# Cross-attention values step with V as the stationary operand, probabilities scaled ahead of the turn, and two tails in one block

**Profile.** One profiled execution on the slowest core, in us unless ns is written; L12 is line 12 of the kernel. 1 busy time (PEld: TensorE's weight loads), 2 busy tenths in 40 slices (PEclk: granted clock), 3 DMA queues, 4 the chain that ended last, 5 costly groups with the idle time before them and its releaser, 6 DMA issues. The chain is left out here.

```text
span 2243.0 us, 33933 instructions
## 1 busy us (share of the span) xinstructions
PE 2172.1 (97%) x11044; PEld 1546.4 (69%) x11044; DVE 1308.7 (58%) x4451; ACT 700.5 (31%) x1989; POOL 209.0 (9%) x230
## 2 busy tenths in 40 slices
PE   7999999999999999999999999999899999879998
PEld 5777677777767777776767777776566666465665
DVE  4736446473644647374554747364557777667885
ACT  2333233233333323233332423333223232212222
POOL 0000000000000000000000000000133333223332
PEclk9999999999999999999999999999899999979999
DMA  7100000010000000000000101011010000000000
GB/s 276 29 20 26 19 22 28 22 28 13 28 22 22 28 13 28 22 28 22 22 19 22 28 22 28 19 32 63 3 41 1 1 0 0 29 1 20 15 19 24
DMA packets 44344, 62.16 MB, mean 28 GB/s; under 512 B 4481, under 2 KB 40001, under 8 KB 43394
## 3 DMA queue, kind: packets, MB, share of 16 engines
q1 hardware_dynamic: 44290, 61.45, 8.6%
HBM read 54.00 MB, written 4.29 MB: 26 GB/s over the span
## 5 line engine op out<-in xcount | busy, mean ns | idle before, releaser
L315 PE MATMUL psLane<-hid,WkT 128*128 128x289 f32 x1536 | 407.5, 410 | 0.0
L322 PE MATMUL psLane<-WvT,hid 128*128 128x384 f32 x1024 | 352.0, 489 | 0.0
L315 PEld LDWEIGHTS psLane<-hid,WkT 128*128 128x128 f32 x1536 | 282.2, 189 | 78.2
L501 ACT ACTIVATE probs<-psLane,nmax 128x289 f32<-128x289 f32 x256 | 126.0, 497 | 455.8 <-DVE nmax L603 455.8
L322 PEld LDWEIGHTS psLane<-WvT,hid 128*128 128x128 f32 x1024 | 188.0, 190 | 112.6
L469 ACT ACTIVATE KT<-psLane 96x289 f32<-96x289 f32 (+2 forms) x384 | 155.5, 405 | 190.3 <-PE psLane L315 188.1
L615 DVE TENSOR_TENSOR O<-psLane,rinv 128x384 f32<-128x384 f32 x64 | 35.7, 558 | 271.1 <-PE psLane L355 248.8
L641 DVE MAX8 top<-work 128x8 f32<-128x257 f32 x512 | 180.3, 415 | 2.7
L305 PE MATMUL psLane<-xnT,WqT 128*128 128x128 f32 x1536 | 178.1, 276 | 0.0
L305 PEld LDWEIGHTS psLane<-xnT,WqT 128*128 128x128 f32 x1536 | 174.0, 192 | 1.7
L381 PE MATMUL psLane<-WoT,OT 128*128 128x512 f32 x384 | 170.2, 600 | 1.4 <-DVE OT L621 1.4
(11 more groups left out here) (185 smaller groups left out, 3248.5 us busy)
## 6 DMA issues: line engine op xcount, KB each, us to landing
hid<-in_ctxT SPq DMA_DIRECT2D x64, 514.0 KB, 3.8
y<-X SPq DMA_DIRECT2D x16, 256.0 KB, 2.1
X<-in_x SPq DMA_DIRECT2D x1, 3840.0 KB, 14.2
WqT<-in_WqT SPq DMA_DIRECT2D x4, 768.0 KB, 11.3
WoT<-in_WoT SPq DMA_DIRECT2D x1, 3072.0 KB, 21.0
Vtail<-Vlat SPq DMA_DIRECT2D x64, 48.0 KB
w_qkv<-in_w_qkv SPq DMA_DIRECT2D x2, 1536.0 KB, 6.4
w_ffn<-in_w_ffn SPq DMA_DIRECT2D x2, 1024.0 KB, 8.5
```

What stands on the lines that cost most here:

```text
L315: mm = pe.matmul(out[:, 0:S], WkT[:, c, P * k:P * k + P], hid[:, j, c, :], start=(c == 0), stop=(c == DC - 1))
L322: mm = pe.matmul(out[:, 0:KW], hid[:, j, c, P * s:P * s + P], WvT[:, c, :], start=(c == 0), stop=(c == DC - 1))
L501: act.activation(probs[:, g, :], psS[:, g % 2, 0:S], ACT.Exp, bias=nmax[:, g:g + 1], scale=XSCALE, accum_out=rsum[:, j % 2, g:g + 1]).then ...
```

**Starting point.**

| what | value |
|---|---|
| median of 3 runs | 2243.41 us (2241.38 to 2246.32) |
| span of the profiled execution | 2243.0 us |
| PE busy | 2172.1 us, 97% |
| PEld busy | 1546.4 us, 69% |
| DVE busy | 1308.7 us, 58% |
| ACT busy | 700.5 us, 31% |
| POOL busy | 209.0 us, 9% |

**Computes.**

```python
x = x + _L0_xattn_ref(_layernorm(x, axis=-1), ctx_4096, L0_xattn_Wq, L0_xattn_Wk, L0_xattn_Wv, L0_xattn_Wo)
...
        hidden = jnp.concatenate([context, latents], axis=1)
        s_len = hidden.shape[1]
        q = (latents @ Wq.T).reshape(b, q_len, H, HD)
        k = (hidden @ Wk.T).reshape(b, s_len, KV, HD)
        v = (hidden @ Wv.T).reshape(b, s_len, KV, HD)
        q = q.transpose(0, 2, 1, 3).reshape(b, KV, G, q_len, HD)
        ...
        scores = jnp.einsum('bkgqd,bksd->bkgqs', q, k) * scale
        attn = jax.nn.softmax(scores.astype(jnp.float32), axis=-1).astype(q.dtype)
        out = jnp.einsum('bkgqs,bksd->bkgqd', attn, v)
        out = out.reshape(b, H, q_len, HD).transpose(0, 2, 1, 3).reshape(b, q_len, H * HD)
        return out @ Wo.T
```

**Change tried.** The values product takes V (128 keys x 96) as the stationary operand and the turned probabilities (128 keys x 128 rows) as the moving one, so that its output comes out as 96 x 128, already turned; the transposes of the output go, and DVE copies it to `OT` in six parts. The division by the row sums can no longer be done on the output, since a row is now a column; DVE multiplies the probabilities ahead of their turn. The 33-key tails of two heads are put side by side and turned as one block of 66; the tail of V stands in a block of 66 x 192 for each pair, with zeros off its diagonal blocks, and its loads become ten DMAs in place of five. The rows of `WoT` are laid out to match.

```diff
-        Vtail = sb("Vtail", [TAIL, TB, KW])
+        Vtail = sb("Vtail", [PAIR, TB, 2, 2 * HD])
         probs = sb("probs", [P, KVH, S])
-        probsT = sb("probsT", [P, 2, 3, P])
-        O = sb("O", [P, KW])
+        tails = sb("tails", [P, 2, 2, TAIL])
+        probsT = sb("probsT", [P, 2, 2, P])
+        tailsT = sb("tailsT", [PAIR, 2, P])
...
             def turn_probs(t, j, g):
                 at = 4 * (TB * t + j) + g
-                pe.wait_ge(exp_done, at + 1)
+                pe.wait_ge(scaled, at + 1)
                 wait(pe, pt_evac, at - 1)
-                for k, (lo, hi) in enumerate(((0, P), (P, 2 * P), (2 * P, S))):
-                    mm = pe.transpose(psPT[0:hi - lo, g % 2, P * k:P * k + P], probs[:, g, lo:hi], ident[:])
+                for k in range(2):
+                    mm = pe.transpose(psPT[:, g % 2, P * k:P * k + P], probs[:, g, P * k:P * k + P], ident[:])
+                if g % 2:
+                    mm = pe.transpose(psPT[0:PAIR, 1, 2 * P:3 * P], tails[:, g // 2].rearrange("p g n -> p (g n)"), ident[:])
                 mm.then_inc(pt_filled, 1)
...
-                out = psO[:, HD * g:HD * g + HD]
-                cols = slice(HD * g, HD * g + HD)
-                pe.matmul(out, probsT[:, g % 2, 0, :], V[:, j % 2, 0, cols], start=True, stop=False)
-                pe.matmul(out, probsT[:, g % 2, 1, :], V[:, j % 2, 1, cols], start=False, stop=False)
-                pe.matmul(out, probsT[0:TAIL, g % 2, 2, :], Vtail[:, j, cols],
+                out = psO[0:HD, P * g:P * g + P]
+                cols, own = slice(HD * g, HD * g + HD), slice(HD * (g % 2), HD * (g % 2) + HD)
+                pe.matmul(out, V[:, j % 2, 0, cols], probsT[:, g % 2, 0, :], start=True, stop=False)
+                pe.matmul(out, V[:, j % 2, 1, cols], probsT[:, g % 2, 1, :], start=False, stop=False)
+                if g % 2 == 0:
+                    pe.wait_ge(pt_evac, 4 * b + g + 2)
+                pe.matmul(out, Vtail[:, j, g // 2, own], tailsT[:, g // 2, :],
                           start=False, stop=True).then_inc(av_done, 1)
...
-            def turn_out(t, j):
...
-                for k in range(NKT):
-                    mm = pe.transpose(psM[:, P * k:P * k + P], O[:, P * k:P * k + P], ident[:])
-                mm.then_inc(m_filled, 1)
...
                     else:
                         v_part(t, j, 1)
-                        turn_out(t, j - 1)
+                        next_turn() if last else xt(t + 1)
                     turn_probs(t, j, 0)
                     turn_probs(t, j, 1)
-                    if j == TB - 1:
-                        next_turn() if last else xt(t + 1)
                     scores(t, j, 1)
...
+            def scale(t, j, h):
+
+                b = TB * t + j
+                pair = slice(2 * h, 2 * h + 2)
+                dve.wait_ge(exp_done, 4 * b + 2 * h + 2)
+                wait(dve, scaled, 4 * b + 2 * h - 2)
+                dve.reciprocal(rinv[:, pair], rsum[:, j % 2, pair]).then_inc(recip_done, 1)
+                wait(dve, pt_filled, 4 * b + 2 * h - 2)
+                dve.wait_ge(recip_done, 2 * b + h + 1)
+                for g in (2 * h, 2 * h + 1):
+                    ins = dve.tensor_scalar(probs[:, g, 0:2 * P], probs[:, g, 0:2 * P], rinv[:, g:g + 1], None, ALU.mult)
+                    if g % 2 == 0:
+                        ins.then_inc(scaled, 1)
+                dve.tensor_tensor(tails[:, h], probs[:, pair, 2 * P:S],
+                                  rinv[:, pair].unsqueeze(2).to_broadcast([P, 2, TAIL]), ALU.mult).then_inc(scaled, 1)
+
             def evac_out(t, j):
 
                 b = TB * t + j
...
-                dve.tensor_tensor(O[:].rearrange("p (g d) -> p g d", g=KVH),
-                                  psO[:, 0:KW].rearrange("p (g d) -> p g d", g=KVH),
-                                  rinv[:].unsqueeze(2).to_broadcast([P, KVH, HD]), ALU.mult).then_inc(o_evac, 1)
-
-            def evac_ot(t, j):
-                dve.wait_ge(m_filled, m_ot(t, j) + 1)
-                dve.tensor_copy(OT[:, :, :, j, :], psM[:, 0:KW].rearrange("p (k r q) -> p k r q", k=NKT, r=G))\
-                   .then_inc(m_evac, 1)
+                for g, tile, lo, hi, at in PARTS:
+                    ins = dve.tensor_copy(OT[lo:hi, tile, :, j, :],
+                                          psO[at:at + hi - lo, P * g:P * g + P].rearrange("p (r q) -> p r q", r=G))
+                ins.then_inc(o_evac, 1)
...
                 for j in range(TB):
+                    row_max(t, j, 0)
                     if j:
                         evac_out(t, j - 1)
-                    row_max(t, j, 0)
-                    topk(t, j, 1)
-                    if j:
-                        evac_ot(t, j - 1)
+                    elif not first:
+                        add_projected(t - 1)
+                    scale(t, j, 0)
                     if j == TB - 1 and not last:
                         evac_xt(t + 1)
+                    topk(t, j, 1)
                     topk(t, j, 2)
                     if j == 1:
                         next_stats() if last else norm_stats(t + 1)
                     if j == 2:
                         next_rows() if last else norm(t + 1)
                     row_max(t, j, 1)
+                    topk(t, j, 3)
+                    scale(t, j, 1)
+                    topk(t, j, 4)
```

More of the change, by code:

```diff
@@ L27 @@
 TAIL = L + 1
+PAIR = 2 * TAIL
+TAIL_LOADS = 2 + 2 * TB
 XSCALE = 1.0 / float(np.sqrt(np.float32(HD)))
@@ L111, in phase_a @@
         Vlat = sb("Vlat", [P, KW])
-        Vtail = sb("Vtail", [TAIL, TB, KW])
+        Vtail = sb("Vtail", [PAIR, TB, 2, 2 * HD])
         probs = sb("probs", [P, KVH, S])
-        probsT = sb("probsT", [P, 2, 3, P])
-        O = sb("O", [P, KW])
+        tails = sb("tails", [P, 2, 2, TAIL])
+        probsT = sb("probsT", [P, 2, 2, P])
+        tailsT = sb("tailsT", [PAIR, 2, P])
+        vlast = sb("vlast", [B, KW])
         OT = sb("OT", [P, NKT, G, TB, L])
@@ L167, in phase_a @@
         pt_evac = sem("pt_evac")
+        recip_done = sem("recip_done")
+        scaled = sem("scaled")
         av_done = sem("av_done")
-        recip_done = sem("recip_done")
         o_evac = sem("o_evac")
@@ L190, in kv_bank @@
             return (kv(t, n) if isinstance(t, int) else n) % 2
-        def m_ot(t, j):
-            return 6 * t + 1 + j if j < TB - 1 else 6 * (t + 1) - 1 - (1 if isinstance(t, int) and t == NT - 1 else 0)
         def m_proj(t):
-            return m_ot(t, TB - 1) + 1
+            return 2 * t + 2 - (1 if isinstance(t, int) and t == NT - 1 else 0)
         def m_xt(t):
-            return 6 * (t - 1) + 4 if not (isinstance(t, int) and t == 0) else 0
+            return 2 * t - 1 if not (isinstance(t, int) and t == 0) else 0
         def over_tiles(eng, body):
@@ L230, in _ @@
             sp.dma_start(WoT[:], a["WoT"]).then_inc(wo_in, 16)
+            sp.wait_ge(zero_done, 3)
             sp.wait_ge(vlast_evac, 1)
-            sp.dma_start(vlast_dram, O[0:B, :]).then_inc(vlast_out, 16)
+            sp.dma_start(vlast_dram, vlast[:]).then_inc(vlast_out, 16)
             sp.wait_ge(vlast_out, 16)
@@ L238, in load_tail @@
                 wait(sp, av_done, 16 * t)
-                sp.dma_start(Vtail[0:1, :, :].rearrange("a j n -> a (j n)"),
-                             vlast_dram[bass.ts(t, TB), :].rearrange("(a j) n -> a (j n)", a=1)).then_inc(vtail_in, 16)
+                last_rows = vlast_dram[bass.ts(t, TB), :].rearrange("(a j) (h n) -> a j h n", a=1, h=2)
+                for odd in range(2):
+                    at, cols = TAIL * odd, slice(HD * odd, HD * odd + HD)
+                    sp.dma_start(Vtail[at:at + 1, :, :, cols], last_rows[:, :, :, cols]).then_inc(vtail_in, 16)
                 wait(sp, kv_evac, kv(t - 1, 20) + 1)
                 for j in range(TB):
-                    sp.dma_start(Vtail[1:TAIL, j, :], Vlat[L * j:L * j + L, :]).then_inc(vtail_in, 16)
+                    latents = Vlat[L * j:L * j + L, :].rearrange("p (h n) -> p h n", h=2)
+                    for odd in range(2):
+                        at, cols = TAIL * odd + 1, slice(HD * odd, HD * odd + HD)
+                        sp.dma_start(Vtail[at:at + L, j, :, cols], latents[:, :, cols]).then_inc(vtail_in, 16)
             load_tail(0)
@@ L266, in _ @@
             pool.memset(top_last[:], GONE).then_inc(zero_done, 1)
-            pool.wait_ge(zero_done, 2)
+            pool.memset(Vtail[:], 0.0).then_inc(zero_done, 1)
+            pool.wait_ge(zero_done, 3)
             def rstd_of(t):
@@ L348, in values @@
                     pe.wait_ge(kv_evac, kv(t, 5 * j + 4) + 1)
-                    pe.wait_ge(vtail_in, 80 * (t + 1))
+                    pe.wait_ge(vtail_in, 16 * TAIL_LOADS * (t + 1))
                     wait(pe, o_evac, b)
-                out = psO[:, HD * g:HD * g + HD]
-                cols = slice(HD * g, HD * g + HD)
-                pe.matmul(out, probsT[:, g % 2, 0, :], V[:, j % 2, 0, cols], start=True, stop=False)
```

(72 more changed lines are left out.)

**Forecast.** The prediction took TensorE, busy 999.70 of 1000 us in the cross-attention stage, to set the time: 2243 - 120 (work removed) + 40 (new waits for VectorE) = 2163 us, with a range of 2115 to 2208 us.

**Effect.** The kernel now needs 3.4% less time.

The changed kernel takes 2166.97 us (median of 4 runs, 2164.8 to 2168.79) against 2244.78 us for the kernel before beside it: a ratio of 0.9656 (95% interval 0.9642 to 0.9669), 77.8 us less.

What follows compares the result with a forecast made beforehand.

Steps and rivals of the forecast that it cites:

- 120 us off TensorE: Cross-attention stage: output transposes, half the tail transposes and a shorter values step together remove about 120 us of TensorE time.
- 40 us given back: TensorE waits for VectorE's scaling in the third and fourth batch of each tile, about 40 us over 16 tiles.
- the 66-row block would run like a full one: Values product: the 66-row tail runs like a full block, saving 0.31 us for each of 256 groups, about 80 us.
- the output's turn: 192 transposes of the values' output go: 31.4 us by their group, counted as 25 from the spacing.
- the spared tail blocks: One of two tail transposes goes for every pair of heads, 128 in all, about 15 us.
- VectorE's added work: Scaling at 0.37 us per 256-element multiplication, tails, second reciprocal and smaller evictions: some 2 us per batch, about 130 us.
- The wait: TensorE waits for the scaling about 1.5 us in each tile's third batch and 0.5 to 1 us in the fourth.
- VectorE has the room: VectorE, busy 544.49 of 1000 us in the cross-attention stage, can take the added work, though it works in order.
- the strongest way to a slower kernel: Scaling late in every batch, 77 us over 128 pairs, values step gaining nothing: about 2280 us; chance of slower 0.06.
- the values step: Values product: each group of six records falls from 1.01 us by 0.31 us, about 80 us over 256 groups.

**Why the prediction was right in its sum, and where a step of it was wrong.**

The forecast was 2163 us, 120 us off TensorE and 40 us given back; measured were 2166.97 us, 77.8 us less than before.

**The main cause is the row count of the tail product.** Before, a product with a contraction of 33 rows stood between products of 128 rows, and such a group of three took 1.01 us; with 66 rows it takes 0.66 us. The kernel before, with nothing changed but the tail contracted over 66 rows, half of them zeros, ran in 2159.66 us, 84 us less than before. The changed kernel with its tail cut to 33 rows ran in 2247.14 us and lost the whole gain. The forecast said that the 66-row block would run like a full one and priced it by the Q projection's 0.116 us per record: 0.31 us a group, 80 us. It was 0.35 us for the group shown in the timeline, and on average 0.33 us: with the 66-row tail alone a whole tile of 16 groups took 93.90 us in place of 99.21, which makes 85 us for 16 tiles, as the run has it. The step held and was sized about 5 us low.

**The limit lies between 64 and 66 rows.** The kernel before with its tail contracted over 64 rows took 2240.64 us (one run) and 99.22 us for a tile, as with 33. The weight loader's records show a part of how it comes about: at 64 rows the tail's load starts only together with its product, and the loader stood idle for 24.0 us in all ahead of these loads; at 66 rows the load starts 0.08 us ahead of its product, and the idle time is none. The rest of the 84 us is not laid to anything by a record. The Trainium skill, "TensorEngine Tiling (Array Packing)", section "Tiling Modes", says that changing the tiling mode, and not just the tile, drains TensorE, and lists 64 rows as the size of the half-array tiles; by that rule a 33-row or 64-row product between full ones would pay on both sides, and the trace agrees so far as the steps into and out of the 33-row tail are wider (0.31 and 0.38 us against 0.22). No record shows the mode itself, so the drain as the reason is argued and not shown. The Trainium skill, "TensorE: Matmul & The Clock Gate", section "Why this matters for your kernels", says that a single product of 32 rows takes the time of one of 128. For a product of 33 rows between products of 128 this case shows otherwise: 0.33 to 0.35 us more for a group of three than with 66 rows. The measurement decides.

**The transposes were sized too high, by about 5 us.** The forecast took 25 us for the output's turn and 15 us for the spared tail blocks, 320 transposes in all, and said that 25 came from the spacing; 192 times the spacing of 0.11 us are 21. With each output turned twice, 192 transposes more, the kernel before took 2261.49 us, 15 to 23 us more by the interval, and a tile 100.52 us in place of 99.21, which is 0.11 us for each of its 12 added transposes. The 320 are worth 35 us by that price (an estimate).

**VectorE's added work was sized rightly.** The forecast had 0.37 us for a scaling and 130 us in all; the multiplication of 256 elements by the inverse row sum took 0.352 us and VectorE's busy time rose from 1308.7 to 1441.4 us, by 133 us.

**The wait was sized rightly, and its reason was the step that failed.** The forecast said that VectorE has the room, since it was busy for 54% of the stage, and that TensorE waits 1.5 us in the third batch of a tile, because the scaling stands behind three top-k steps there, and 0.5 to 1 us in the fourth. The trace shows 1.7 and 0.7 us, and 36.2 us of idle in all. What the forecast named as the strongest way to a slower kernel, a scaling that comes late for each of 128 pairs of heads, did not happen: there were 33 waits. But it is not the order that costs the time, as the forecast had it: the order of VectorE's work decides only where the wait falls, and VectorE has no room in the third batch. The windows of the changed kernel over one third batch, from one first row maximum of VectorE to the end of its top-k steps:

```profile
832.36:848.28 15.92, 14.37 (x75) 10.88 (x74) 15.11 (x63) 6.59 (x21) 0.00 (x0) 1.00 0.12 34
```

VectorE works through these 15.9 us with no wait, TensorE is busy for 14.4. The room that the average shows lies mostly in the part of the tile with the projections: from 860 to 905 us VectorE is busy for 17.85 of 45 us. With the scaling moved ahead in the third batch and VectorE's work unchanged, the wait of the third batch went and came back in the fourth, 36.8 us in all for 36.2, and the kernel took 2187.71 us, since the longer pause also cost clock. With the same order and 2.2 us of top-k work per tile left out behind the scaling, it took 2141.19 us and waited 11.7 us. So with the scaling in its earlier place the amount of VectorE work in the third batch sets the wait. Whether less work alone, in the old order, would have helped wasn't tried.

**What the rest of the change brought, beyond the longer tail.** The kernel before with the 66-row tail alone took 2159.66 us and the whole change 2166.97 us, so the exchange of the operands, with the scaling and the six copies that it needs, lost 7 us. In the middle of the stage the two are level, 93.90 and 93.97 us for a tile: the spared transposes, 2.2 us for a tile, are given back by the pauses of 2.4 us. The 7 us lie for the most part at the two ends of the stage, where TensorE waits 3.1 us for the first tail blocks and 3.0 us for the last scaling, and the granted clock behind these two pauses is 0.50 (51.1 to 53.5 us) and 0.64 (1515.6 to 1519.5 us).

**The sum.** By these prices 85 and 35 us came off TensorE, 120 us as forecast; to the measured 78 us that leaves 42 us given back, in place of 40. The trace has it likewise: TensorE's busy time fell from 2172.1 to 2055.6 us, and the rest of the span, in which it stood still, grew from 70.9 to 108.7 us. That the total of 120 us was met so exactly is luck, since the values step was sized about 5 us low and the transposes about as much too high.

**What to carry to other kernels.**

Look for float32 products with a short contraction between products of 128 rows (33 and 64 rows were tried here): padding the contraction to 66 rows with zeros made the group of three a third shorter, and it needs no new layout. It was worth more alone (84 us) than together with the exchange of the operands (78 us). So before a layout is changed, try by itself the one term that carries most of the forecast. Before work is moved to an engine that is 54% busy, read its busy time in the very stretch where it will land, between the two points at which the others wait for it. When a wait is moved by reordering, see whether it is gone or has joined another one: one long wait can cost more than two short ones of the same sum.

**What the runs showed of the hardware.**

- A product with 66 rows of contraction in a group with 128-row products has starts 0.22 us apart; with 33 or 64 rows the group takes 0.33 to 0.35 us more, and the whole kernel 80 to 84 us. With 33 rows it is so with either operand stationary (128 or 96 columns).
- A float32 transpose more in a run of transposes takes 0.11 us (12 of them made a tile of 99.21 us one of 100.52).
- After a single pause of 2.4 us of TensorE (860.48 to 862.89) the granted clock was 0.56 over the next 3.9 us, in the kernel with the third batch's scaling moved ahead; nine other tiles of it show the same, a pause of this length and transposes of 1.11 us in place of 0.60 behind it. In the changed kernel, after its pause of 1.7 us, it was 1.00 (the windows are the pause and what follows it):

```profile
840.90:842.60 1.70, 0.16 (x2) 0.00 (x0) 1.59 (x7) 1.57 (x6) 0.00 (x0) 1.00 0.92 298
843.40:846.00 2.60, 2.60 (x11) 1.51 (x10) 2.55 (x10) 0.62 (x3) 0.00 (x0) 1.00 0.00 0
```

The two pauses of a tile there cost their 2.4 us and little more; the same 2.4 us in one piece cost 1.5 us on top. Whether the length of the pause alone decides this wasn't tried; the one long pause has transposes ahead of it (from 860.04) and behind it, the pause of 1.7 us has products ahead of it and transposes behind.
